# The first expert layer of a two-layer attention and expert model: its 64 experts in pairs

### What does this kernel compute?

```python
buf = jnp.zeros((E, CAP, h)).at[expert_id, pos].set(x[token_idx])   # E=64, CAP=256, h=256
h1 = jnp.einsum('ech,ehf->ecf', buf, w1)                            # w1: (64, 256, 2*128)
g = jax.nn.silu(h1[..., :I]) * h1[..., I:]                          # I=128
y = jnp.einsum('eci,eih->ech', g, w2)                               # w2: (64, 128, 256)
perm_y = y[expert_id, pos]
out = jnp.zeros((T, h)).at[token_idx].add(perm_y * perm_probs[:, None])
```

### What was edited?

In TensorE's program a new function `pair` makes the first products of two experts, then the turns of the next two, then the output products of the two. ScalarE's program takes two silus and then copies out two results. VectorE's takes two gates and then copies two turned inputs. SyncE's program, the buffers, the tiles and the waits inside each step stay as they are.

```diff
--- before.py
+++ after.py
@@ -999,23 +999,22 @@
                 last.then_inc(s["y"], 1)
 
 
-            turn(0, 0)
-            for i in range(DEEP):
-                first(0, i)
-                turn((0, 1)[i == DEEP - 1], (i + 1) % DEEP)
-                if i >= 1:
-                    second(0, i - 1)
-            with pe.Fori(1, BODIES - 1) as body:
-                for i in range(DEEP):
-                    first(body, i)
-                    turn(body + 1 if i == DEEP - 1 else body, (i + 1) % DEEP)
-                    second(body - 1 if i == 0 else body, (i - 1) % DEEP)
-            for i in range(DEEP):
-                first(BODIES - 1, i)
-                if i < DEEP - 1:
-                    turn(BODIES - 1, i + 1)
-                second(BODIES - 2 if i == 0 else BODIES - 1, (i - 1) % DEEP)
-            second(BODIES - 1, DEEP - 1)
+            def pair(body, i, last=False):
+                for j in (i, i + 1):
+                    first(body, j)
+                if not last:
+                    for j in (i, i + 1):
+                        turn(body + 1 if i == 2 else body, (j + 2) % DEEP)
+                for j in (i, i + 1):
+                    second(body, j)
+
+            for i in (0, 1):
+                turn(0, i)
+            with pe.Fori(0, BODIES - 1) as body:
+                for i in (0, 2):
+                    pair(body, i)
+            pair(BODIES - 1, 0)
+            pair(BODIES - 1, 2, last=True)
 
         @block.scalar
         def _(act):
@@ -1036,15 +1035,12 @@
                 act.wait_ge(s["y_out"], e + 1 + 2)
                 act.dma_start(at(y_out, e), y[i][:, :, :]).then_inc(s_saved[i], 16)
 
-            for i in range(DEEP):
-                silu(0, i)
-                if i >= 1:
-                    leave(0, i - 1)
-            with act.Fori(1, BODIES) as body:
-                for i in range(DEEP):
-                    silu(body, i)
-                    leave(body - 1 if i == 0 else body, (i - 1) % DEEP)
-            leave(BODIES - 1, DEEP - 1)
+            with act.Fori(0, BODIES) as body:
+                for i in (0, 2):
+                    for j in (i, i + 1):
+                        silu(body, j)
+                    for j in (i, i + 1):
+                        leave(body, j)
             for i in range(DEEP):
                 act.wait_ge(s_saved[i], 16 * BODIES + 16)
 
@@ -1066,18 +1062,20 @@
                 dve.wait_ge(s["y"], e + 1 + DEEP - 2)
                 nc.vector.tensor_tensor(g[i % 2][:, :], sg[i % 2][:, :], ps_h[i % 2][:, CAP0:2 * CAP0], ALU.mult).then_inc(s["gated"], 1)
 
-            xT_copy(0, 0)
-            for i in range(1, DEEP):
+            for i in (0, 1):
                 xT_copy(0, i)
-                gate(0, i - 1)
-            with dve.Fori(1, BODIES - 1) as body:
-                for i in range(DEEP):
-                    xT_copy(body, i)
-                    gate(body - 1 if i == 0 else body, (i - 1) % DEEP)
-            for i in range(DEEP):
+            with dve.Fori(0, BODIES - 1) as body:
+                for i in (0, 2):
+                    for j in (i, i + 1):
+                        gate(body, j)
+                    for j in (i, i + 1):
+                        xT_copy(body + 1 if i == 2 else body, (j + 2) % DEEP)
+            for i in (0, 1):
+                gate(BODIES - 1, i)
+            for i in (2, 3):
                 xT_copy(BODIES - 1, i)
-                gate(BODIES - 2 if i == 0 else BODIES - 1, (i - 1) % DEEP)
-            gate(BODIES - 1, DEEP - 1)
+            gate(BODIES - 1, 2)
+            gate(BODIES - 1, 3)
 
     return programs
```

### What did one profiled run look like?

How to read it: one execution, slowest core, us unless ns; L and a number is a source line. 1 busy time by engine, 2 the same in 40 slices (tenths; PEclk the granted TensorE clock), 3 DMA queues, 4 the chain that set the end, 5 groups by cost and what they waited for, 6 DMA issues and landing times. The chain is left out here.

```text
span 1454.7 us, 23046 instructions
## 1 busy us (share of the span) xinstructions
PE 1380.1 (95%) x7248; PEld 911.0 (63%) x7248; DVE 776.9 (53%) x2162; ACT 657.1 (45%) x1443; POOL 549.2 (38%) x719
## 2 busy tenths in 40 slices
PE   7779999999996999998899999999999999999997
PEld 4446676667765777776444444444444677667886
DVE  7657777767821333332577677677656386521111
ACT  3446666653332323322467666666666212332221
POOL 0177878750772000004546636634344101222111
PEclk9979999999998999999999999999999999999999
DMA  7776555513765888987612122110110342112440
GB/s 256 231 225 205 157 194 170 168 30 115 260 244 186 283 283 277 286 281 264 235 66 88 58 73 73 60 58 30 41 48 1 68 165 73 40 50 73 150 168 25
DMA packets 176501, 209.31 MB, mean 144 GB/s; under 512 B 25285, under 2 KB 149993, under 8 KB 176400
## 3 DMA queue, kind: packets, MB, share of 16 engines
q1 hardware_dynamic: 141328, 153.93, 33.4%
q10 hardware_dynamic: 26624, 33.56, 6.4%
q0 software_dynamic: 8448, 20.55, 4.2%
HBM read 125.57 MB, written 84.97 MB: 145 GB/s over the span
## 5 line engine op out<-in xcount | busy, mean ns | idle before, releaser
L1224 POOL TENSOR_SCALAR a_prob<-a_prob,a_recip 128x512 f32<-128x512 f32 x256 | 174.7, 695 | 207.0 <-DVE a_recip L1357 206.5
L1425 ACT ACTIVATE a_prob<-a_ps_s,a_nmax 128x512 f32<-128x512 f32 x256 | 174.2, 686 | 88.2 <-DVE a_nmax L1352 80.5
L565 ACT ACTIVATE a_pT<-a_ps_t 128x512 f32<-128x512 f32 x256 | 150.3, 601 | 101.5 <-PE a_ps_t L505 92.2
L485 POOL TENSOR_SCALAR a_low<-a_low,a_nmax 128x512 f32<-128x512 f32 x256 | 173.9, 701 | 57.0 <-DVE a_nmax L542 57.0
L1352 DVE TENSOR_REDUCE a_nmax<-a_ps_s 128x1 f32<-128x512 f32 x256 | 163.6, 681 | 47.4 <-PE a_ps_s L1270 47.2
L1279 PEld LDWEIGHTS a_ps_t<-c_ident,a_prob 128*128 128x128 f32 x1024 | 109.6, 140 | 100.8 <-issue 61.6
L505 PE MATMUL a_ps_t<-c_ident,a_low 128*128 128x128 f32 x1024 | 155.1, 274 | 1.1 <-POOL a_low L485 1.1
L505 PEld LDWEIGHTS a_ps_t<-c_ident,a_low 128*128 128x128 f32 x1024 | 129.1, 142 | 24.7 <-POOL a_low L485 3.0
L1279 PE MATMUL a_ps_t<-c_ident,a_prob 128*128 128x128 f32 x1024 | 140.1, 280 | 1.8 <-POOL a_prob L1224 0.9
L1061 DVE COPY e_xT<-e_ps_x 128x512 f32<-128x512 f32 x64 | 44.2, 691 | 176.2 <-PE e_ps_x L977 176.2
L1366 DVE COPY a_pT<-a_ps_t 128x512 f32<-128x512 f32 x128 | 88.3, 690 | 82.5 <-PE a_ps_t L1279 82.1
(11 more groups left out here) (282 smaller groups left out, 2139.8 us busy)
## 6 DMA issues: line engine op xcount, KB each, us to landing
scratch_xe<-a_blank SPq DMA_DIRECT2D x36, 512.0 KB, 4.6
e_w<-in_L_ffn_w SPq DMA_DIRECT2D x64, 256.0 KB, 2.8
e_rows<-scratch_xe SPq DMA_DIRECT2D x64, 256.0 KB, 4.1
scratch_y<-e_y ACTq DMA_DIRECT2D x64, 256.0 KB, 4.0
e_w<-in_L_ffn_w SPq DMA_DIRECT2D x64, 128.0 KB, 3.4
a_kT<-scratch_kT SPq DMA_DIRECT2D x16, 512.0 KB, 3.6
a_v<-scratch_v SPq DMA_DIRECT2D x16, 512.0 KB, 4.4
a_qs<-scratch_qp SPq DMA_DIRECT2D x96, 64.0 KB, 3.1
```

The lines of the kernel that those rows point to most:

```text
L485: nc.gpsimd.tensor_scalar(low[u % LOW][:, :], low[u % LOW][:, :], -1.0, nmax[:, u:u + 1], ALU.mult, ALU.add).then_inc(s["shifted"], 1)
L565: nc.scalar.activation(pT[n % 2][h][:, :, t * P:(t + 1) * P], ps_t[w % TB][:, :].rearrange("p (k s) -> p k s", k=NT), ACT.Exp).then_inc(s[ ...
L1224: nc.gpsimd.tensor_scalar(prob[w % PROBS][:, h, :], prob[w % PROBS][:, h, :], recip[:, 2 * w + h:2 * w + h + 1], 1.0, ALU.mult, ALU.mult). ...
L1425: nc.scalar.activation(prob[u % PROBS][:, h, :], ps_s[u % 2][h][:, :], ACT.Exp, bias=nmax[:, 2 * u + h:2 * u + h + 1], accum_out=total[:, ...
```

### How long did it take before?

| | us |
|---|---|
| time, median of 3 runs | 1457.2 (1456.6 to 1459.31) |
| time of the profiled execution | 1456.43 |
| its span | 1454.7 |
| first products L988, first and last start | 453.1 to 661.1 |
| PE busy over the span | 1380.1 (95%) |
| DVE busy over the span | 776.9 (53%) |
| ACT busy over the span | 657.1 (45%) |
| mean granted TensorE clock | 0.982 |

### What was predicted before the run?

The prediction took a loop through SyncE's transfers to bound the small experts: 6.6 us per pair against 6.42, so 5.5 us more, plus under 1 us at the stage's start. Likeliest 1463 us, range 1448 to 1473.

### Did it help?

The edit cost 2.0% of the run time.

The changed kernel takes 1485.7 us, the median of four runs (1484.78 to 1485.9), against 1456.9 us before: a ratio of 1.0202, with a 95% interval from 1.0178 to 1.0225. That is 28.8 us more. The direction was forecast; the size was not, and the time lies outside the range of 1448 to 1473 us.

A forecast was written before the change was run, and what follows sets the result against it.

The forecast's parts named there:

- TensorE is nearly full before: Small experts, 3.21 us apart: twelve 256-column matmuls of about 0.22 us with the transposes take 3.08 us of TensorE.
- Pairing hides the wait for the copy of xT: First products' remaining 0.13 us wait per expert for VectorE's copy is hidden: 0.13 x 62, about 8 us gained.
- The loop through SyncE's order: Output product, weight issue, rows issue, landing, turn: 6.74 us per pair where 6.42 were needed, 10 us more over 31.
- how much room the rows had before: Rows of 2k+5, issued behind weights of 2k+4, were needed four experts later before the change, one pair later after.
- The landing in the loop: Rows' transfer after issue: 4.1 us with DMA engines 0.90 busy, shortened by say 0.15 us in a slower loop.
- The way to the other side: If the burst finds empty queues and rows land within 3.4 us, the loop no longer binds: about 1450 us.

### Why the time rose, and why by 29 us rather than 6

**The main cause.** In the changed kernel the rows of an odd expert are loaded behind the weights of the even one, those wait for an output product, and the turn of the odd expert stands ahead of the output product of the next pair. This closes a loop of one pair: output product, weights, rows, landing, turn, output product. In one pair of the changed kernel's trace it measures 1.06 + 1.14 + 4.91 + 0.49 = 7.60 us (issue of the weights, issue of the rows behind them, their landing, turn), where TensorE's own work is 6.2 us and a pair took 6.49 us before. Opened at either end it is gone: with the rows of both experts issued ahead of both weights the kernel took 1444.2 us instead of 1485.7, and with only the second turn put behind the first output product 1448.1 us.

**TensorE is nearly full before, 3.08 us of work per expert: right.** With the rows of both experts issued ahead of both weights, TensorE is busy 174.9 of 175 us, and the trace shows 175 x 16 / 905 = 3.09 us per expert.

**Pairing hides the wait for the copy of xT, worth 8 us: right in kind, a little small.** With the rows of both experts issued ahead of both weights the kernel is 12.4 us faster than before, and the expert stage 11.8 us shorter (208.0 to 196.2 us). In the steady stretch a pair goes from 6.49 to 6.19 us; over 31 pairs that is 9.3 us. The rest was not traced. One part of the 9.3 us is not the copy: the prediction took every expert at 3.21 us, but before the change about every fourth takes 3.38 us (544.65 to 548.03), with a gap in TensorE's issue ahead of its first products (14 such gaps of up to 0.5 us from 475 to 650 us), and the trace with the loads regrouped has none there.

**The loop through SyncE's order sets the pace: right.** Three of its four pieces were read from the kernel before and came out as read: 1.06 and 1.14 us exactly, 0.44 us as 0.49 us. Off by one, without effect on the sum, is how much room the rows had before: the prediction says that they were needed four experts later, the trace shows three. They were issued at 543.64 us and turned at 550.80, so a landing of 4.1 us had 3 us to spare, and in the changed kernel it has none.

**The landing in the loop, 4.1 us and then 0.15 us less: wrong, and this is the step that failed.** The term was put at 3.95 us. It measured 4.9 us in the pair whose four pieces stand above, and 5.0 us in the median of the stage. The prediction corrected it downwards, because a slower loop leaves the DMA engines less busy on average. The average did fall, from 0.90 to 0.76, and the landing still rose, in a pair whose transfers come in one burst: they are issued within 3.3 us (561.44 to 564.75), and the DMA engines are busy 0.05 of one microsecond and 0.74 to 1.09 of each of the next five. When w1 loads were cut to half their bytes, the landing fell from 5.0 to 4.4 us and the kernel from 1485.7 to 1473.3 us. So the bytes around the rows are shown to be a part of their landing; that the burst accounts for all of the rise from 4.1 us is not shown. The prediction named the burst and gave it no price. With 4.91 in place of 3.95 the sum per pair is 7.55 or 7.6 instead of 6.6 us, or 1.13 to 1.18 us above 6.42 over 31 pairs: 35 to 37 us, of which the stage shows 32.7 and the whole kernel 28.8.

The Trainium skill (DMA: Bandwidth & Descriptors, Queues, rings and completion order) says that the increment of a semaphore at the end of a transfer lands only after all earlier writes of the same DMA engine, across its queues. Such a rule would let the stores on ScalarE's queue lengthen the landing of the rows too; no run here can show it, as none changes the stores. Halving the w1 loads changed SyncE's queue alone, and its effect on the rows would follow from shared DMA engines as well.

**The way to the other side (rows land within 3.4 us, 1450 us): did not happen.** It needed empty queues; the DMA engines are nearly idle at the start of the burst (0.05), but the burst fills them ahead of the rows and beside them.

**What the prediction left out: ScalarE's table load.** Because the first body of four experts is no longer written out ahead of the loop, the changed kernel loads a table in 1.28 us in each of 16 bodies, where the kernel before does so once; 15 more could have explained 19 us. With the load taken out of the loop the kernel took 1489.1 us against 1485.7, so it explains none. The Trainium skill (ScalarE activation tables: per-element evaluation and per-set limits, Table sets in the compiler and the runtime) says that table loads are placed block by block. The traces are in keeping with that: 16 loads in the stage with the loop from the first body on, and one, ahead of the loop, where the first body is written out.

### What carries over to other kernels?

When the order on a compute engine changes, draw the loop of who waits for whom through the queue that issues the transfers, even if its program is untouched: a load that stands behind another load's wait inherits that wait, and what had three experts' time to land (7.2 us here) may now hold up the very next pair. If such a loop binds, price it with the landing of a transfer in the burst that the new order makes, and not with the median of the old one; fewer bytes per us on average do not mean an earlier landing. Group the issues as the work is grouped: the rows of both experts ahead of the weights of both turned a loss of 29 us into a gain of 12.

### What did the runs show of the hardware?

The landing of one load of 256 KB moved with what was issued around it, not with the mean busy share of the DMA engines (medians of 64 loads): 4.1 us at a DMA share of 0.90 in a steady flow, 5.0 us at 0.76 in bursts, 4.4 us at 0.72 in bursts with 256 KB per pair less. With the rows issued in twos and nothing waiting for them it was 4.7 us at 0.91, and there it cost nothing; with only the second turn put behind the first output product it was 4.9 us at 0.90.
